# Eight attention batches in one unrolled block, with the next batch's first products ahead of the last values

### What does this kernel compute?

```
y = combine(pairs of the first expert layer)                 # sum of the K0 = 2 weighted expert rows
x = x1 + y                                                   # [8 batches, 512 tokens, 256]
c = x @ (wi + 2*common/expert low-rank).T ; c = relu(c)      # _L1_cond: 256 -> 1024 -> 256
c = c @ (wo + 2*common/expert low-rank).T
Q = c @ Wq.T ; K = c @ Wk.T ; V = c @ Wv.T                   # 8 heads, rank 64, V 256 wide per head
x = x + sum over heads of softmax(Q K^T) V                   # _L1_attn
a = layernorm(x + relu(x @ down + b) @ up + b)               # _L1_cond2, the adapter, per batch
x = x + top-4-of-32 experts(a) + shared experts(a)           # _L1_ffn
```

### What was edited?

The blocks, the loop and the clears between batches give way to one block in which all eight batches are written out, with semaphore counts that run on. Wait values therefore have the batch number in them. The low-rank products and the transposes of the next batch's combined rows stand between the last two values products of a batch, and VectorE combines the next batch's rows behind score unit 4. The input of a batch alternates between two buffers. The adapter of the batch before starts behind the first feed product, and the routing products of the batch before stand ahead of the first projection. For score units 0 and 1, two projections stand between the first and the second pair of transposes, and ScalarE copies the first pair ahead of the next exponentials. The first scores stand behind the projection that follows the early ones. Two weights (wi, wo) are loaded ahead of the block, the other five after the first low-rank weights, rows and input. Some buffers now share memory with V, the probabilities and the shared experts' hidden tile.

```diff
-            with nc.Block() as block:
-                @block.sync
-                def _(sp):
-                    load_lora(sp, 0)
-                    fetch_first(sp, 0)
-                    sp.wait_ge(weights_in, 16 * 7)
+            rooms = [x, xa]
+            attentions()
             clear_semaphores()
-            combine_and_feed(0, None)
-            attention(0, None)
-            clear_semaphores()
-            with nc.Fori(1, B) as b:
-                combine_and_feed(b, b - 1)
-                attention(b, b - 1)
-                clear_semaphores()
...
+        def attentions():
...
+                        load_lora(sp, 0)
+                        fetch_first(sp, 0)
+                        load_x(sp, 0)
+                        for t, name in ((Wq, "Wq"), (Wk, "Wk"), (Wv, "Wv"), (Wg1, "Wg1"), (Wsh, "Wsh")):
+                            sp.dma_start(t[:], a[name]).then_inc(w_attn, 16)
+                        for b in range(B):
+                            load_adapter(sp, b)
+                            if b + 1 < B:
+                                load_lora(sp, b + 1)
+                                sp.wait_ge(q_acc, TT * (b + 1))
+                                fetch_first(sp, b + 1)
+                                load_x(sp, b + 1)
+                            if b:
+                                second_store(sp, b - 1, v, b - 1)
...
+                            for f in range(JF):
+                                if f >= 2:
+                                    pe.wait_ge(l_r, JF * b + f - 1)
+                                product(pe, ps[:, f % 2, :], [(wie[:, k, f * P:(f + 1) * P], xb[:, k, :])
+                                                              for k in range(DC)], l_h)
+                                if b and f == 0:
+                                    pe.wait_ge(d_w, 16 * b)
+                                    pe.wait_ge(p_xa, DC * b)
+                                    adapter_pe(pe, ad, 0, rooms[(b - 1) % 2], b - 1)
+                                if b and f in (1, 3, 5):
+                                    adapter_pe(pe, ad, (f + 1) // 2, rooms[(b - 1) % 2], b - 1)
+                                if f == 3:
+                                    weights_out(b)
...
+                        weights_in(0)
+                        turn_sums(0)
+                        for b in range(B):
+                            feed(b)
+                            if b:
+                                pe.wait_ge(d_ya, DC * b)
+                                second_pe(pe, v, 0, rooms[(b - 1) % 2], b - 1)
+                            for i in range(EARLY):
+                                project(b, i)
+                                if b and i in parts:
+                                    second_pe(pe, v, parts[i], rooms[(b - 1) % 2], b - 1)
+                            project(b, EARLY)
+                            scores(b, 0)
+                            for i in range(EARLY + 1, EARLY + 4):
+                                project(b, i)
+                            scores(b, 1)
+                            for u in range(NH):
+                                if u and u + 1 < NH:
+                                    scores(b, u + 1)
+                                turn_unit(b, u, 0)
+                                turn_unit(b, u, 1)
+                                if u < 2:
+                                    project(b, EARLY + 4 + 2 * u)
+                                    project(b, EARLY + 5 + 2 * u)
+                                else:
+                                    values(b, u - 2)
+                                turn_unit(b, u, 2)
+                                turn_unit(b, u, 3)
+                            values(b, NH - 2)
+                            if b + 1 < B:
+                                weights_in(b + 1)
+                                turn_sums(b + 1)
+                            values(b, NH - 1)
...
+                            for u in range(NH):
+                                if 2 <= u < NH - 1:
+                                    exps(b, u + 1)
+                                i, q = u // 2, u % 2
+                                for m in (0, 2):
+                                    if u < 2 and m == 2:
+                                        exps(b, u + 1)
+                                        evacuate(b, EARLY + 4 + 2 * u)
+                                        evacuate(b, EARLY + 5 + 2 * u)
+                                    act.wait_ge(p_tp, TT * (NH * b + u) + m + 1)
...
+                                turned(b, u, 3)
+                                if u == 4 and b + 1 < B:
+                                    combine(b + 1)
+                            if b + 1 < B:
+                                feed_weights(b + 1)
+                                feed_input(b + 1)
+                            dve.wait_ge(p_pv, NH * (b + 1))
+                            for j in range(DC):
+                                dve.tensor_tensor(rooms[b % 2][:, j, :], rooms[b % 2][:, j, :], ps[:, 6 + j, :],
+                                                  ALU.add).then_inc(p_xa, 1)
```

More of the change, by code:

```diff
@@ L315, in _ @@
                 def _(sp):
[L316 to L319, removed]
+                    for t, name in ((wi, "wi"), (wo, "wo")):
+                        sp.dma_start(t[:], a[name]).then_inc(w_feed, 16)
+            return wi, wo, Lr, Wg1, Wq, Wk, Wv, Wsh
         for M, n in ((M0, "first"), (M1, "second")):
@@ L1557, in adapter_pe @@
             elif part == 2:
-                pe.wait_ge(d_y, DC)
-                product(pe, ps[:, 7, :], [(mean[:, :], v.yy[:, k, :]) for k in range(DC)], d_mn)
-            else:
-                pe.wait_ge(d_sq, DC)
-                product(pe, ps[:, 6, :], [(mean[:, :], v.sq[:, k, :]) for k in range(DC)], d_var)
-        def adapter_act(act, v, part):
+                pe.wait_ge(d_y, DC * (k + 1))
+                product(pe, ps[:, 3, :], [(mean[:, :], v.yy[:, j, :]) for j in range(DC)], d_mn)
+            else:
+                pe.wait_ge(d_sq, DC * (k + 1))
+                product(pe, ps[:, 2, :], [(mean[:, :], v.sq[:, j, :]) for j in range(DC)], d_var)
@@ L1742, in attention, with load_adapter, load_x @@
-        def attention(b, before):
+        def load_adapter(sp, b):
+            if b:
+                sp.wait_ge(d_ya, DC * b)
+            sp.dma_start(ids[0:1, 1:2], a["profile"][b]).then_inc(d_id, 16)
+            sp.wait_ge(d_id, 16 * (b + 1))
+            profile = sp.value_load(ids[0:1, 1:2], min_val=0, max_val=7)
+            sp.dma_start(wa[:, :], a["Wad"][profile]).then_inc(d_w, 16)
+        def load_x(sp, b):
+            if b >= 2:
+                sp.wait_ge(d_y, DC * (b - 1))
+                sp.wait_ge(h_xt, TT * DC * (b - 1))
+            sp.dma_start(rooms[b % 2][:, :, :], x1d[b]).then_inc(q_ld, 16)
@@ L1763, in _ @@
                     def _(pool):
-                        if before is not None:
-                            send_rows(pool, M1, v)
-                            pool.wait_ge(M1.listed, b * (16 * TT * K1))
+                        for k in range(B - 1):
+                            if k:
+                                pool.wait_ge(M1.listed, 16 * TT * K1 * k)
+                            send_rows(pool, M1, v, k)
+                        pool.wait_ge(M1.listed, 16 * TT * K1 * (B - 1))
                     @block.sync
@@ L1780, in _, with weights_in @@
+                        sp.wait_ge(d_w, 16 * B)
+                        sp.wait_ge(r_out, 32 * (B - 1))
                     @block.tensor
                     def _(pe):
-                        def project(i):
+                        def weights_in(b):
+                            pe.wait_ge(l_w, 16 * (b + 1))
+                            if b:
+                                pe.wait_ge(p_ex, TT * NH * b)
+                            for i in range(4):
+                                q = slice(2 * R * i, 2 * R * (i + 1))
+                                product(pe, ps[:, i, :], [(Lr[q, 0:P], Lr[q, P:P + 512])], l_lo)
@@ new lines, in turn_sums @@
+                        def turn_sums(b):
+                            if b:
+                                pe.wait_ge(p_ta, 2 * NH * b)
+                                pe.wait_ge(p_td, 2 * NH * b)
+                            for t in range(TT):
+                                pe.wait_ge(q_acc, TT * b + t + 1)
+                                for j in range(DC):
+                                    pe.transpose(ps[:, 4 + j, t * P:(t + 1) * P], acc[:, t, j * P:(j + 1) * P],
+                                                 ident[:, :]).then_inc(q_tr, 1)
@@ new lines, in weights_out, with feed @@
+                        def weights_out(b):
+                            for h in range(2):
+                                for i in range(4):
+                                    q = slice(2 * R * i, 2 * R * (i + 1))
```

(122 more changed lines are left out.)

410 lines of the change are left out of this document (165 added, 245 removed).

### Where does the old version spend its time?

How to read it: one execution, slowest core, us unless ns; L and a number is a source line. 1 busy time by engine, 2 the same in 40 slices (tenths; PEclk the granted TensorE clock), 3 DMA queues, 4 the chain that set the end, 5 groups by cost and what they waited for, 6 DMA issues and landing times. The chain is left out here.

```text
span 4050.5 us, 36523 instructions
## 1 busy us (share of the span) xinstructions
PE 3383.1 (84%) x10476; PEld 1695.8 (42%) x10477; DVE 2396.0 (59%) x2992; ACT 1485.8 (37%) x2754; POOL 632.3 (16%) x753
## 2 busy tenths in 40 slices
PE   4788888787878786589969999999999999978991
PEld 2233333333323332256624444444444444436771
DVE  4599999999999999622214343434343344342335
ACT  2545444453535353133313232332323232323440
POOL 0000202020202020123300011010101010106771
PEclk9899999999989898799979999999999999988995
DMA  2122222222222222422120101010101010135447
GB/s 78 48 73 82 78 85 72 86 74 80 76 79 76 82 74 81 162 83 66 61 107 1 33 19 41 10 50 6 46 5 46 5 46 5 46 137 165 151 148 272
DMA packets 160948, 297.58 MB, mean 73 GB/s; under 512 B 27618, under 2 KB 84578, under 8 KB 159586
## 3 DMA queue, kind: packets, MB, share of 16 engines
q1 hardware_dynamic: 136914, 236.09, 18.1%
q0 software_dynamic: 20352, 57.17, 3.9%
q10 hardware_dynamic: 3600, 3.35, 0.2%
HBM read 202.37 MB, written 94.16 MB: 73 GB/s over the span
## 5 line engine op out<-in xcount | busy, mean ns | idle before, releaser
L1147 PE MATMUL ps<-hs,ident 128*128 128x512 f32 x1024 | 544.6, 682 | 238.8 <-DVE hs L1256 238.8
L1250 DVE TENSOR_TENSOR_SCAN hs<-dA,hs 128x2048 f32<-128x2048 f32 x128 | 565.4, 4417 | 6.7
L409 POOL COPY rows<-new_slot 128x64 f32<-128x64 f32 x48 | 25.6, 562 | 2920.2 <-DVE new_pl L535 2897.2
L1834 PE MATMUL ps<-pT,V 128*128 128x512 f32 x1024 | 449.3, 593 | 7.0 <-DVE pT L1942 7.0
L1205 ACT ACTIVATE dA<-dl,w_An 128x511 f32<-128x511 f32 x512 | 326.0, 709 | 339.1 <-DVE hs L1250 337.4
L1147 PEld LDWEIGHTS ps<-hs,ident 128*128 128x128 f32 x1024 | 217.6, 219 | 553.3 <-DVE hs L1256 284.0
L1242 DVE TENSOR_TENSOR hs<-u,bb 128x2048 f32<-128x2048 f32 x128 | 292.4, 2284 | 10.1 <-PE ps L1147 9.4
L1256 DVE TENSOR_TENSOR hs<-hs,cb 128x2048 f32<-128x2048 f32 x128 | 289.9, 2266 | 0.0
L1834 PEld LDWEIGHTS ps<-pT,V 128*128 128x128 f32 x1024 | 190.2, 190 | 226.8 <-issue 218.1
L1379 POOL DMA_INDIRECT slots<-og,idt x232 | 241.8, 1042 | 272.7 <-DVE og L1467 197.7
L405 POOL DMA_INDIRECT sorted<-rows,new_pl x192 | 266.3, 1387 | 63.6 <-issue 43.9
(11 more groups left out here) (292 smaller groups left out, 5116.3 us busy)
## 6 DMA issues: line engine op xcount, KB each, us to landing
bb<-bcd SPq DMA_DIRECT2D x128, 256.0 KB, 3.5
cb<-bcd SPq DMA_DIRECT2D x128, 256.0 KB, 3.2
xg<-sorted SPq DMA_DIRECT2D x232, 136.0 KB, 2.1
slots<-zeros SPq DMA_DIRECT2D x136, 128.0 KB, 3.2
mb<-modd SPq DMA_DIRECT2D x64, 256.0 KB, 4.0
qrg<-slots SPq DMA_DIRECT2D x16, 1024.0 KB, 8.4
rg<-slots SPq DMA_DIRECT2D x36, 256.0 KB, 3.3
w_Lr<-in_Lora SPq DMA_DIRECT2D x9, 576.0 KB, 3.7
```

Source lines behind the costliest of these rows:

```text
L1147: ins = pe.matmul(ps[:, j, :], ident[:, :], m.hs[:, N % 3, j, :], start=False, stop=(N % NS == NS - 1))
L1250: dve.tensor_tensor_scan(state, m.dA[:, N % 2].rearrange("p j t -> p (j t)"), state, 0.0, ALU.mult, ALU.add).then_inc(s_h, 1)
L1834: ins = pe.matmul(ps[:, 6 + j, :], V[:, m, h * D + j * P:h * D + (j + 1) * P], pT[:, i % 2, h % 2, m, :], start=(h == 0 and m == 0), stop= ...
```

### How long did it take before?

| | |
|---|---|
| time, median of 3 runs | 4055.92 us (4038.67 to 4058.45) |
| time of the profiled execution | 4052.32 us |
| span of the profiled execution | 4050.5 us |
| TensorE (PE) busy | 3383.1 us, 84% |
| VectorE (DVE) busy | 2396.0 us, 59% |
| ScalarE (ACT) busy | 1485.8 us, 37% |
| GpSimd (POOL) busy | 632.3 us, 16% |
| TensorE busy in 2100 to 2150 us | 47.88 of 50 us |
| TensorE busy in 2450 to 2500 us | 48.57 of 50 us |
| TensorE busy in 2550 to 2600 us | 49.27 of 50 us |

### What did the forecast say?

TensorE was taken as the limit through the eight attention batches, so its gaps count. Terms of 18 + 10 + 22 + 13 + 13 + 6 = 82 us, less about 4, gave 4055.9 - 78, about 3978 us, range 3955 to 4010.

### Faster or slower?

Run time went down by 2.3%.

| | before | after |
|---|---|---|
| time, median | 4055.92 us | 3957.16 us |
| profiled execution's own time | 4052.32 us | 3959.05 us |
| its span | 4050.5 us | 3957.3 us |
| PE busy in the span | 3383.1 us | 3352.7 us |
| mean granted clock in the span | 0.929 | 0.937 |

The ratio after to before is 0.9766, with a 95% interval of 0.9736 to 0.9797: 98.8 us faster by the medians, 93.2 us by the spans of the two profiled executions. The executions of either kernel differ by up to 20 us among themselves, and the part ahead of this stage differs by as much between profiles. Before it runs from 2108.53 to 3600.95 us, after from 2097.22 to 3508.22 us.

A forecast was written before the change was run, and what follows sets the result against it.

The forecast's parts named there:

- The gap at the block's end: Between batches: block ends with semaphore clears hold TensorE about 2.6 us per batch; the new order removes 7 x 2.6, about 18 us.
- The entry into the projections: Entry into the attention block: 11.4 us in 8 waits of 1.4; routing products cover it in seven batches, 10 us gained.
- The wait at score unit 1: Second pair of transposes: 8 waits of 2.8 us, from ScalarE's late copy of the pair before; copying first gains 22 us.
- Half-rate work: Scores behind the transposes' gap took 3.67 us against 1.99; without the gap, 1.7 us back in each batch, 13 us.
- The start: Stage start: low-rank weights wait behind two weights instead of all, row fetch no longer waits; 13 of 33.9 us gained.
- Small waits: Waits for weight sums and of scores behind the last evacuation: some 6 us gained.
- 4 us lost to new waits at the adapter: New short waits where the adapter needs the sums of the last values: about 4 us lost.
- Slow code in a block eight times as long: Attention batches: engines wait for instructions in the long block, 15 us per batch, ending about 4098 us; given little chance.

### Why was the prediction right, and where its terms were wrong?

The forecast was 3978 us in a range of 3955 to 4010, and the kernel took 3957.16. The direction and the place were right. The sum was 78 us and the gain 98.8, so the time lies only 2 us inside the fast end of the range.

The main cause of the measured outcome is that TensorE, which bounds this stage, lost three kinds of gap (at the batch boundary, at the entry into the projections and at score unit 1) and the half-rate work that followed them. In the stretch from the first query product to the last values product it was idle for 74.8 us before and 22.9 after, and its busy time for the same 4616 instructions went from 1417.6 to 1388.1 us as the granted clock went from 0.98 to 1.00. Before, the clock stood at half in 18 stretches of that work, each worth 1.6 to 1.7 us; after, in none. That is 51.95 + 29.47 = 81.42 us of a span that became 93.2 us shorter; 12.6 us more came at the start of the stage and 0.5 behind the last values, and the work ahead of the stage differed by 1.3 us the other way. The cause is shown in both directions. With three orders of the work put back inside the new block (two projections around score unit 1, the next batch's first products ahead of the last values, and a wait for y ahead of the routing products) the stretch was 1497.7 us long, against 1411.0 after and 1492.4 before, still without barriers, clears or a loop.

Point by point:

- **The gap at the block's end, 18 us from 7 x 2.6.** It went, and so did the 8.5 us that TensorE waited for VectorE's weight sums, which the prediction had only in its term of small waits. The prediction put the gap down to the barrier and clears and counted on the new order to remove it. The runs show that the order is needed: with no barrier at all, and only the next batch's products moved behind the last values, the gap was 2.8 us per boundary again and the stretch 31.5 us longer. The block alone, without that order, would have kept these 31.5 us.
- **The entry into the projections, 10 us.** Before, TensorE stood here at the barrier between a batch's two blocks; after, only batch 0 has a wait, for ScalarE's copy of y. Right: 11.4 us in eight waits became 1.3 in one. A wait for y put back there alone cost 10.6 us.
- **The wait at score unit 1, 22 us.** Right, and read against the profile's label. The label named the normalised scores from VectorE; the prediction named ScalarE's late copy. With that order put back alone, waits of 2.7 to 2.8 us returned in all eight batches and the stretch was 25.3 us longer.
- **Half-rate work, 13 us.** This is the mis-sized term: it measured 29.5 us. The prediction took 1.7 us from one row, the scores behind the gap at unit 1, and multiplied by eight batches. For that place it was right: all eight batches had a stretch at half rate there, 12.9 us together in the transposes and scores. What it left out is that the other gaps had it too, in ten more stretches. Seven stood at the boundaries, where the low-rank products fell from 10.8 to 8.0 us, and the adapter's two groups of products from 17.0 to 13.1 and from 18.5 to 13.2, 12 us in all. Three stood behind the entry into the projections, where the routing products, the transposes and the query products fell by 5.7 us. The three places add up to 30.6 us, and the transposes are a little slower in the new order. The granted clock of short windows behind each gap would have shown it.
- **The start, 13 us.** The low-rank weights are asked for behind two weights instead of seven. Right: TensorE's first gap fell from 33.9 to 20.75 us, and 12.6 us reached the first query product.
- **Small waits, 6 us gained, and 4 us lost to new waits at the adapter.** The net, 2 us, came out near the truth by luck, as the errors cancelled. The weight sums and the scores' waits gave 14.0 us, not 6. The adapter cost nothing. But 10.0 us of new waits appeared at score unit 0 and 1.5 at the scores, where the prediction looked for nothing. The net measured is 14.0 - 11.5 = 2.5 us.
- **Slow code in a block eight times as long, 4098 us, given little.** Right to give it little: the kernel before with its loop written out took 4048.88 us, with a ratio of 0.9986 (0.9968 to 1.0004), and no wait for code shows.

The new wait at score unit 0 has its own cause. The change puts the first scores behind one projection. VectorE's normalisation of unit 0 then meets the third of GpSimd's row copies. This is VectorE's timeline after:

```profile
2498.75 3.22 DVE L1966 TENSOR_SCALAR pp<-pp,rs 128x512 f32<-128x512 f32 x4
```

And this is GpSimd's timeline after, in the same microseconds:

```profile
2499.80 1.05 POOL L418 COPY rows<-rows 128x1024 f32<-128x1024 f32 x1
```

Four instructions that took 1.67 us in batch 0, which has no row copy, took 3.22 here, and the longest of all took 1929 ns where the median is 481. The Trainium skill, "GPSIMD Engine Reference", section "8. Key points", says that GpSimd shares its memory interfaces with VectorE, with contention for some of VectorE's instructions. By that rule the trace agrees so far as the slow group runs beside the copy. With the scores put back to their old place the longest such instruction was 511 ns, the 10.0 us wait was gone, and the stretch was 5.1 us shorter. That the copy does it is argued from the overlap and its absence; the copy itself was not moved or removed.

What stays open is which gap drops the clock. These are the half-rate stretches of the attention part in one profiled execution of each kernel, by the gap that they stand behind; a stretch twice as long counts as two.

| kernel | score unit 1 (8 gaps, 2.7 to 2.8 us) | batch boundary (7 places, 2.2 to 2.8 us) | routing products (7 gaps, 1.3 to 1.4 us) | all |
|---|---|---|---|---|
| before | 8 | 7 | 3 | 18 |
| before, loop written out | 8 | 3 | 4 | 15 |
| after | no gap | no gap | no gap | 0 |
| after, order around unit 1 put back | 5 | no gap | no gap | 5 |
| after, next batch's products behind the last values | no gap | 6 | no gap | 6 |
| after, with the wait for y | no gap | no gap | 0 | 0 |
| after, these three together | 13 | 3 | 7 | 23 |

Of the seven at the boundary in the kernel before, three stand behind the wait of 1.9 us for the weight sums that follows the barrier, and one stretch of double length counts as two. The five kernels after also have seven gaps of 1.2 to 1.5 us each at score unit 0, and none of these has half rate behind it. A gap's length alone does not decide it: the gap of 1.27 us ahead of the routing products dropped the clock in none of seven batches alone, and in all seven with two other gaps per batch present. The three together cost 18 us more busy time than the sum of each alone.

### What carries over to other kernels?

Where one engine bounds a stage, list its gaps with what stands in front of and behind each, and price each gap twice: its own length, and the granted clock of the next few microseconds of work. When a block boundary costs time, look for work of the next piece that can stand ahead of the last long product of this one; removing the barrier alone didn't fill the gap here, since behind it stood a wait of 2.8 us for VectorE's sums. And where a wait's label names an engine that had long been done, look at the program order of the others: here the 2.8 us put down to VectorE were ScalarE's copy, behind four exponentials and two evacuations.

### What did the runs show of the hardware?

- In an otherwise full stretch, a gap of 2.8 us in TensorE's work had a stretch at a clock of 0.50 behind it in eight of eight cases in the kernel before, in six of seven in another kernel, and gaps of 2.7 to 2.8 us in five of eight in a third. Each stretch cost 1.6 to 1.7 us of extra busy time. Gaps of 1.27 us had it in none of seven cases in one kernel, and in all seven in another that differed only in gaps elsewhere.
- A gap of 1.27 us with no half rate behind it added 0.24 us to TensorE's busy time beside its own length.
- A GpSimd copy of 128 x 1024 float32, 1.05 us long, went with a VectorE tensor-scalar instruction of 1.93 us in place of 0.48.
- A barrier of all engines with semaphore clears and the loop's branch made a gap of 2.33 to 2.65 us. With the branch gone the gap was still 2.20 to 2.34 us.
- Seven copies of a batch's code in place of a loop showed no wait for instructions, with 65 packets on the instruction queue in place of 36.
